# One shift row instead of eight in the score operand, and the v projections of four batches moved into the attention of batch 0

**Trace summary.** One profiled execution on the slowest core, in us unless ns is written; L12 is line 12 of the kernel. 1 busy time (PEld: TensorE's weight loads), 2 busy tenths in 40 slices (PEclk: granted clock), 3 DMA queues, 4 the chain that ended last, 5 costly groups with the idle time before them and its releaser, 6 DMA issues.

```text
span 1281.8 us, 20476 instructions
## 1 busy us (share of the span) xinstructions
PE 1228.8 (96%) x8049; PEld 500.0 (39%) x8049; DVE 495.8 (39%) x1333; ACT 1119.0 (87%) x1074; POOL 79.0 (6%) x110
## 2 busy tenths in 40 slices
PE   8899999999999999999999999999999999999996
PEld 5422222323332322233223322332324666666674
DVE  4312003223231422233132323222233798788886
ACT  5699999999999999999999999999998464656554
POOL 1000000000000000000010000000000011011110
PEclk9999999999999999999999999999999999999999
DMA  7516104111311231041114103112201323333330
GB/s 245 181 50 173 30 30 130 36 38 52 124 40 47 61 106 39 29 137 35 57 56 116 39 29 118 49 38 96 63 14 66 117 106 141 149 126 110 143 140 25
DMA packets 48386, 108.25 MB, mean 84 GB/s; under 512 B 7456, under 2 KB 26784, under 8 KB 46240
## 3 DMA queue, kind: packets, MB, share of 16 engines
q1 hardware_dynamic: 47136, 102.72, 24.5%
q10 hardware_dynamic: 1152, 4.19, 1.0%
HBM read 73.08 MB, written 33.82 MB: 83 GB/s over the span
## 4 chain that ended last, share of the span: by engine, by line
PE 48%; ACT 31%; issue 12%; DVE 6%; POOL 2%; DMA 2%; ACTq 0%; POOLq 0%; DVEq 0%
ACT p_sb L937 28%; PE psum L860 19%; PE psum L256 11%; PE psum L1097 5%; PE psum L1122 3%; PE psum L1126 2%; PE psum L334 2%; DVE act_h L1250 2%; POOL rstd L1075 1%; PE psum L868 1%; PE psum L594 1%; DVE h_lo L1258 1%; ACT o_t L1198 1%; DVE st L624 1%; ACT act_h L1218 1%
## 5 line engine op out<-in xcount | busy, mean ns | idle before, releaser
L937 ACT ACTIVATE p_sb<-psum 128x1536 f32<-128x1536 f32 (+1 forms) x683 | 919.7, 1614 | 4.5 <-POOL neg_half L576 3.4
L860 PE MATMUL psum<-p_sb,v_w 128*32 128x512 f32 x4096 | 546.7, 606 | 0.1
L256 PE MATMUL psum<-q_sb,k_sb 32*128 32x512 f32 x2048 | 344.3, 495 | 27.0 <-ACT p_sb L937 24.4
L256 PEld LDWEIGHTS psum<-q_sb,k_sb 32*128 32x128 f32 x2048 | 128.4, 181 | 495.3 <-ACT p_sb L937 483.6
L974 DVE COPY o_sb<-psum 128x512 f32<-128x512 f32 x64 | 44.2, 691 | 353.1 <-PE psum L860 353.1
L1097 PE MATMUL psum<-parts,w_hi 128*128 128x512 f32 x384 | 149.3, 470 | 0.0
L860 PEld LDWEIGHTS psum<-p_sb,v_w 128*32 128x32 f32 x4096 | 80.6, 108 | 126.7 <-issue 125.0
L1218 ACT ACTIVATE act_h<-psum 128x512 f32<-128x512 f32 x128 | 74.1, 603 | 39.2 <-PE psum L1097 39.0
L977 DVE RECIPROCAL r_sb<-psum 128x16 f32<-128x16 f32 x64 | 16.5, 257 | 219.4 <-PE psum L868 219.4
L1097 PEld LDWEIGHTS psum<-parts,w_hi 128*128 128x128 f32 x384 | 70.9, 188 | 42.7 <-issue 30.6
L1097 PE MATMUL psum<-parts,w_lo 128*128 128x512 f32 x192 | 75.7, 394 | 0.0
(11 more groups left out here) (113 smaller groups left out, 860.1 us busy)
## 6 DMA issues: line engine op xcount, KB each, us to landing
q_sb<-q_rows SPq DMA_DIRECT2D x32, 512.0 KB, 3.7
qk_all<-comb_rows SPq DMA_DIRECT2D x8, 2048.0 KB, 7.2
q_rows<-parts SPq DMA_DIRECT2D x24, 512.0 KB, 5.0
k_rows<-parts SPq DMA_DIRECT2D x24, 512.0 KB, 5.0
k_sb<-k_rows SPq DMA_DIRECT2D x128, 96.0 KB
q_sb<-comb_rows SPq DMA_DIRECT2D x8, 1024.0 KB, 4.8
k_sb<-comb_rows SPq DMA_DIRECT2D x8, 1024.0 KB, 6.9
x_sb<-in_xT ACTq DMA_DIRECT2D x8, 512.0 KB, 6.2
```

The source lines that it names most:

```text
L256: mm = pe.matmul(psum[:, i % (2 * TRIPLE)], k_sb[rows, u, t * P:(t + 1) * P].bitcast(F32R), q_sb[rows, u, c * NC:(c + 1) * NC].bitcast(F32 ...
L860: mm = pe.matmul(psum[32 * j:32 * j + 32, 6 + o % 2], v_w[:, u, t, j, :], p_sb[:, (first_unit + j) % P_RING, :], start=(t == 0), stop=(t = ...
L937: act.activation(p_sb[:, at:at + len(units), :], psum[:, bank:bank + len(units), :], ACT.Exp).then_inc(exps, 1)
```

**Starting point.**

- time, median of 3: 1284.33 us (1282.79 to 1284.73)
- profiled execution: time, span: 1283.45 us, 1281.8 us
- TensorE busy: 1228.8 us (96%)
- ScalarE busy: 1119.0 us (87%)
- VectorE busy: 495.8 us (39%)
- GpSimd busy: 79.0 us (6%)
- moved by DMA: 108.25 MB, mean 84 GB/s

**Computes.**

```python
qkv = jnp.einsum('bnc,cd->bnd', x, w_qkv)          # x: 8 x 1024 x 128, w_qkv: 128 x 384
q, k, v = (qkv[0], qkv[1], qkv[2])                 # 16 heads of 8
q = q * scale
attn = jnp.einsum('bhnd,bhmd->bhnm', q, k)
attn = jax.nn.softmax(attn, axis=-1)
out = jnp.einsum('bhnm,bhmd->bhnd', attn, v)
x = _layernorm(x + out @ w_proj + b_proj)
x = _layernorm(x + ffn(x))                         # shared silu FFN and 8 gated experts
```

**Patch.** Two things change. The sum of a head's 8 bound rows, which TensorE makes in any case, is now copied out of PSUM by VectorE (`make_shift`) and stored as one row of the head, with one zero row beside it, instead of the 8 rows. `q_rows` has 26 rows a head instead of 32; the rows of `q_sb` that no load writes are zeroed once by GpSimd, and a load of `q_sb` is four transfers instead of one. The shift of a batch is stored one batch later in SyncE's stream. And the projection makes v of batches 0, 5, 6 and 7 only; v of batches 1 to 4 is made in the eight windows w of batch 0's attention, half a batch in each (`late_v` on TensorE, `take_late_v` on VectorE), from halves of x that GpSimd's queue loads again (`load_half`). The load of x for batch n+2 then waits for the k and q matmuls of batch n where there are no v matmuls.

```diff
+LATE_V = (1, 2, 3, 4)
...
         def load_q(sp, g, u):
-            sp.dma_start(q_sb[:, u], q_rows[bass.ds(g * GROUP, GROUP)].rearrange(
-                "h r n -> (h r) n")).then_inc(q_in[u], 16)
+            if g < 2:
+                sp.wait_ge(q_zero, 1)
+            for j in range(GROUP):
+                sp.dma_start(q_sb[ROWS * j:ROWS * j + SHIFT + SHIFTS, u],
+                             q_rows[bass.ds(g * GROUP + j, 1)].rearrange("h r n -> (h r) n")).then_inc(q_in[u], 16)
...
                     for u in range(2):
-                        sp.wait_ge(bound_out, count(it, 2, u + 1))
-                        sp.dma_start(q_rows[bass.ds((it * 2 + u) * HEADS, HEADS), SHIFT:ROWS, :],
-                                     bound[:, u].bitcast(F32)).then_inc(shift_stored[u], 16)
+                        if not first or u:
+                            store_shift(it * 2 + u - 1)
...
+                def store_shift(n):
+                    sp.wait_ge(shift_made, n + 1)
+                    sp.dma_start(q_rows[bass.ds(n * HEADS, HEADS), SHIFT:SHIFT + SHIFTS, :],
+                                 row_shift[:, n % 2].bitcast(F32)).then_inc(shift_stored[n % 2], 16)
...
-                        wait(pe, v_out, count(it, 2, u))
-                        for t in range(NT):
-                            mm = pe.matmul(v_ps[:, t], x_sb[:, u, t * P:(t + 1) * P], w_sb[:, 2 * C:3 * C],
-                                           start=True, stop=True)
-                        mm.then_inc(v_mm, 1)
+                        if it * 2 + u not in LATE_V:
+                            pe.wait_ge(w_v_in, 16)
+                            wait(pe, v_out, v_made(it * 2 + u))
+                            for t in range(NT):
+                                mm = pe.matmul(v_ps[:, t], x_sb[:, u, t * P:(t + 1) * P], w_v[:],
+                                               start=True, stop=True)
+                            mm.then_inc(v_mm, 1)
...
                 def load_x(it, u):
-                    wait(act, v_mm, count(it, 2, u - 1))
+                    n = it * 2 + u - 2
+                    if n in LATE_V:
+                        act.wait_ge(qk_mm, 2 * n + 2)
+                    elif n >= 0:
+                        act.wait_ge(v_mm, v_made(n + 1))
...
-                    wait(act, shift_stored[u], count(it, 16, 0))
                     wait(act, bound_mm, count(it, 2, u - 1))
...
                         bounds(it, u)
-                        act.wait_ge(v_mm, count(it, 2, u + 1))
+                        if it * 2 + u in LATE_V:
+                            continue
+                        act.wait_ge(v_mm, v_made(it * 2 + u + 1))
...
             def vector_project(dve):
+                dve.memset(row_shift[:].bitcast(F32), 0.0).then_inc(row_zero, 1)
+                dve.wait_ge(row_zero, 1)
...
+                def make_shift(n):
+                    wait(dve, shift_stored[n % 2], n // 2 * 16)
+                    dve.tensor_copy(row_shift[:, n % 2, 0], b_ps[0:HEADS]).then_inc(shift_made, 1)
...
             def gpsimd_project(pool):
+                pool.memset(q_sb[:], 0.0).then_inc(q_zero, 1)
...
+                def load_half(w):
+                    if w >= 2:
+                        pool.wait_ge(late_mm, w - 1)
+                    at = (LATE_V[0] * CH + w) * NC
+                    pool.dma_start(x_halves[w % 2][:], xT[:, at:at + NC]).then_inc(half_in[w % 2], 16)
...
+                def late_v(w):
+                    pe.wait_ge(half_in[w % 2], 16 * (w // 2 + 1))
+                    pe.wait_ge(o_norm, w)
+                    for t in range(CT):
+                        mm = pe.matmul(psum[:, 6 + (w + 1) % 2, t * P:(t + 1) * P], x_halves[w % 2][:, t * P:(t + 1) * P],
+                                       w_v[:], start=True, stop=True)
+                    mm.then_inc(late_mm, 1)
...
-                            if off == turn_off + TRIPLE and not first:
-                                front(b, w)
+                            if off == turn_off + TRIPLE:
+                                if first:
+                                    late_v(w)
+                                else:
+                                    front(b, w)
...
-                            if off == 0 and w > 0 and not first:
-                                bank_taken(b, w - 1)
+                            if off == 0 and w > 0:
+                                if first:
+                                    pe.wait_ge(late_out, w)
+                                else:
+                                    bank_taken(b, w - 1)
...
-                    if k in (1, 2):
-                        act.wait_ge(shift_stored[k - 1], B // 2 * 16)
+                    if k in (2, 4):
+                        act.wait_ge(shift_stored[k // 2 - 1], B // 2 * 16)
...
+                def take_late_v(w):
+                    n, c = LATE_V[w // CH], w % CH
+                    dst = va[:, n + 1].rearrange("p (g t d) -> p g t d", g=HEADS // GROUP, t=NT)[:, :, c * CT:(c + 1) * CT]
+                    dve.wait_ge(late_mm, w + 1)
+                    dve.tensor_copy(dst, psum[:, 6 + (w + 1) % 2].rearrange("p (t g d) -> p g t d", t=CT, d=GROUP * D)).then_inc(late_out, 1)
```

More of the change, by code:

```diff
@@ L103, in seq_postln_moe_kernel @@
     K_ORDER = (HI, HI, LO)
-    q_rows = nc.dram_tensor("q_rows", [B * HEADS, ROWS, N], F32, kind="Internal").ap()
+    SHIFTS = 2
+    q_rows = nc.dram_tensor("q_rows", [B * HEADS, SHIFT + SHIFTS, N], F32, kind="Internal").ap()
     k_rows = nc.dram_tensor("k_rows", [B * HEADS, SHIFT, N], F32, kind="Internal").ap()
@@ L148, in seq_postln_moe_kernel @@
         turned = sb("turned", [C, NC])
+        w_v = sb("w_v", [C, C])
+        x_half = sb("x_half", [C, NC])
+        x_halves = (turned, x_half)
+        half_in = [sem(f"half_in{i}") for i in range(2)]
+        w_v_in = sem("w_v_in")
+        late_mm = sem("late_mm")
+        late_out = sem("late_out")
         u1 = sb("u1", [P, CT, C])
@@ L193, in seq_postln_moe_kernel @@
         k_ones = sem("k_ones")
+        q_zero = sem("q_zero")
         hi_out = sem("hi_out")
@@ L236, in load_k, with v_made @@
                              k_rows[bass.ds(g * GROUP + j, 1)].rearrange("h r n -> (h r) n")).then_inc(k_in[u], 16)
+        def v_made(n):
+            return sum(b not in LATE_V for b in range(n))
         UNITS = ITS * STEPS * GROUP
@@ L252, in scores_of @@
                 if j == 0 and c == 0 and t == 0:
-                    pe.wait_ge(q_in[u], 16 * (it + 1))
+                    pe.wait_ge(q_in[u], K_LOADS * (it + 1))
                     pe.wait_ge(k_in[u], K_LOADS * (it + 1))
@@ L266, in seq_postln_moe_kernel @@
         with ExitStack() as ctx:
-            w_sb = sb("w_sb", [C, 3 * C], ctx=ctx)
+            w_sb = sb("w_sb", [C, 2 * C], ctx=ctx)
             x_sb = sb("x_sb", [C, 2, N], ctx=ctx)
@@ L272, in seq_postln_moe_kernel @@
             bound = sb("bound", [C, 2, N], F32R, ctx=ctx)
+            row_shift = sb("row_shift", [HEADS, 2, SHIFTS, N], F32R, ctx=ctx)
+            row_zero = sem("row_zero")
+            shift_made = sem("shift_made")
             head_f = sb("head_f", [C, HEADS], ctx=ctx)
@@ L282, in seq_postln_moe_kernel @@
             bound_mm = sem("bound_mm")
-            bound_max = sem("bound_max")
+            b_seen = sem("b_seen")
             b_step = sem("b_step")
@@ L300, in sync_project @@
             def sync_project(sp):
-                sp.dma_start(w_sb[:], w_qkv).then_inc(w_in, 16)
+                sp.dma_start(w_sb[:], w_qkv[:, 0:2 * C]).then_inc(w_in, 16)
+                sp.dma_start(w_v[:], w_qkv[:, 2 * C:3 * C]).then_inc(w_v_in, 16)
                 def body(it, first, last):
                     for u in range(2):
-                        sp.wait_ge(bound_out, count(it, 2, u + 1))
-                        sp.dma_start(q_rows[bass.ds((it * 2 + u) * HEADS, HEADS), SHIFT:ROWS, :],
-                                     bound[:, u].bitcast(F32)).then_inc(shift_stored[u], 16)
+                        if not first or u:
+                            store_shift(it * 2 + u - 1)
                         if first and u == 0:
@@ L318, in body @@
                             load_q(sp, 1, 1)
+                def store_shift(n):
+                    sp.wait_ge(shift_made, n + 1)
+                    sp.dma_start(q_rows[bass.ds(n * HEADS, HEADS), SHIFT:SHIFT + SHIFTS, :],
+                                 row_shift[:, n % 2].bitcast(F32)).then_inc(shift_stored[n % 2], 16)
                 unrolled(B // 2, body)
+                store_shift(B - 1)
             def tensor_project(pe):
@@ L351, in bound_sums @@
                     pe.wait_ge(bound_out, count(it, 2, u + 1))
-                    wait(pe, bound_max, count(it, 2, u))
+                    wait(pe, shift_made, count(it, 2, u))
                     for c in range(CH):
@@ L362, in tensor_project @@
                     pe.matmul(psum[:, 0], ident[:], qk_all[:, 0, 0, 0:NC], start=True, stop=True)
```

(75 more changed lines are left out.)

**After the run.** The kernel needs nearly the same time, 0.22% more.

| | before | after |
|---|---|---|
| time, median of 20 runs each | 1284.03 us (1281.77 to 1286.92) | 1287.23 us (1284.69 to 1289.09) |
| span of the profiled execution | 1281.8 us | 1284.2 us |
| granted clock in it | 0.997 | 0.993 |

The ratio is 1.0022, 95% interval 1.0016 to 1.0029: the kernel became 3.2 us slower by the medians, where 6 us faster was forecast.

The account below looks back on a forecast made before the run. TensorE was taken to pace the projection where x is in time, DMA its middle, with the load of x the new limit there, and ScalarE busy throughout the attention. Sum: 1284.3 - 6.5 + 0.5 = 1278.3 us, between 1273.5 and 1283.

Parts of the forecast that it names:

- Batch 5 starts 6 us earlier, as a load of x takes 6 us, and the batches behind it keep their 5.68 us: Projection: two batches take about 1.3 + 6 + 3.9 = 11.2 us; batch 5 starts 6 us earlier, later batches keep 5.68.
- batch 3, forecast at 3.9 us: Projection: without their v matmuls, batches 1 to 4 would run at 3.9 us each, but for the loads of x.
- the 6.5 that the sum had taken off: Whole kernel: the 6.5 us gain subtracted from 1284.3 us, before 0.5 us was added for the attention.
- two batches take a load and 5 us: Projection: 1.3 us until the load of x starts, 6 us load, 3.9 us batch; about 11.2 us, 5.6 a batch.
- Each batch stores 384 KB less, which takes 1.2 us of DMA time away: Projection: shift stores of 128 KB instead of 512 at 328 GB/s save 1.2 us a batch, some 5 us of waiting.
- The moved v matmuls are 32 of 0.11 us, 3.6 us, and fit into TensorE's spare 6% of the attention beside at most 0.5 us: Attention: 3.6 us of late v matmuls fit beside TensorE's 18.83 busy of 20 us, costing at most 0.5 us.
- 4 x 1.78 = 7.1 us off the projection: Projection: v matmuls of four batches leave the path, 7.1 us of the 12 us removed, most of one half not coming.
- The way to a slower kernel that the prediction named: Each late v delays scores about 1 us in eight windows and x loads eat the gain: 1290 us; slower, chance 0.04.

**Why the prediction was wrong.**

**The main cause: what the projection no longer computes hardly shortened it, because its batches were waiting for DMA transfers, above all while the attention's first loads of k and q run; and the v matmuls cost time where they were moved to.** The forecast was 6 us faster (1278.3 us), measured were 3.2 us more (1287.23 against 1284.03 us, ratio 1.0022). With the four batches' v moved and the 8 bound rows stored as before, the ratio is 1.0021; with one row stored and no v moved it is 0.9995. So it is the moved v that makes the kernel slower. With the first loads of k and q put behind the loads of x, and all else as in the changed kernel, the ratio is 0.9988, and the last bound sums of the projection start 5.2 us earlier.

**Batch 5 starts 6 us earlier, as a load of x takes 6 us, and the batches behind it keep their 5.68 us: the step that failed.** Batch 5 started 3.2 us earlier (36.44 against 39.63 us), batch 6 only 0.9 us (44.53 against 45.41, 8.1 us behind batch 5 and not 5.68), and the first exp 0.6 us.

- For batch 5 the load took 6.2 us, near the forecast's 6, but it was issued late: batch 3, forecast at 3.9 us, took 5.7, with its k matmuls at half clock.
- For batch 6 the load itself was the miss. It was issued at 35.00 us into the loads of `q_sb` and `k_sb`, some 800 KB each, and took 9.5 us. In the kernel before, too, the loads of batches 3 to 6 had taken 7.0, 8.3, 7.1 and 7.5 us; 6.2 us is the median of all eight.

With the loads of k and q moved, the loads of x in this stretch took 3.7 to 4.0 us, batch 5 started 6.4 us earlier than in the kernel before (33.20), batch 6 at 39.45, where the forecast comes to 39.3, and the last bound sums 5.8 us earlier (51.72 against 57.51), near the 6.5 that the sum had taken off. The mechanism was in the prediction (a load starts only when its buffer is free; two batches take a load and 5 us), but the price of the load was not taken from the transfers that stand beside it.

**Each batch stores 384 KB less, which takes 1.2 us of DMA time away: mis-sized.** From 20 to 40 us the DMA moved 243 GB/s instead of 328, a quarter less, but was busy for 89% instead of 96% of the time, so about 1.4 us came free in 20 us, not 1.2 a batch. Bytes alone did not set what these transfers cost. The Trainium skill ("DMA: Bandwidth & Descriptors", section on why a DMA increments its semaphore by 16) says that a transfer is spread over the largest number of engines up to 16 that divides the outermost dimension of both its sides: as an estimate by this rule of the Trainium skill, the new `q_sb` load of 26 rows would use 13 engines with 2 rows each, four of them the same 8 rows for an engine as the old load of 128 rows. The fall of the rate at a nearly unchanged busy share is of this kind; no trace here shows which engine carried what.

**The moved v matmuls are 32 of 0.11 us, 3.6 us, and fit into TensorE's spare 6% of the attention beside at most 0.5 us: mis-sized by a factor of more than two.** The forecast itself took 4 x 1.78 = 7.1 us off the projection for the same matmuls: 8 tiles of v are 16 pieces of 0.11 us in the trace. A moved v of half a batch is 4 tiles, 8 pieces, and took 1.09 us in the chain, 8.7 us in all eight windows. A window of batch 0's attention is 14.2 us of exps; TensorE was busy for 12.96 of them before and for 14.20 now, so it became the limit, and every kernel with all of the moved v lost 1.3 to 2.0 us there behind the eighth exp, the one with the row alone nothing. With three quarters of the matmuls left out in six windows nothing was lost between the 51st and the 91st exp, where the changed kernel lost 1.1 us.

**What the forecast didn't have: the clock.** TensorE's waits for x of 3.1 and 2.6 us were followed by half clock, at which k matmuls took 3.67 and 3.35 us instead of 1.98. The Trainium skill ("TensorE: Matmul & The Clock Gate", section on how oscillation bites in real kernels) says that TensorE, when it waits long for a DMA, starts the next stretch at the lower clock; the trace agrees. What that costs depends on what comes behind it. In the changed kernel little of it arrived: with idle matmuls in the two waits the clock stayed up, but the load of batch 6 still took 9.2 us and the batch started at 44.63 us instead of 44.53 (of batch 5 that run says nothing, as the idle matmuls themselves ran until its start). With the v moved and the 8 rows stored as before, batch 5 took 8.7 us instead of 5.8, though the x of batch 6 was there 2.0 us ahead of its end, and the first exp came 2.1 us later than in the kernel before.

At the start of the attention it cost too. At half clock TensorE takes 2.6 us for an exp's scores and eight of the matmuls that weigh v, instead of 1.4, and ScalarE needs 1.36 for an exp. The profiled execution of the changed kernel loses 1.6 us over eight exps there, with the half clock lasting until 9.7 us behind the first exp instead of 6.7. In all eight profiled kernels the loss (0 to 3.2 us) rises with this time (6.7 to 12.8 us). The pair that was profiled may make it look larger than it mostly is: the kernel before was profiled at a granted clock of 0.997, and the median of its 58 timed runs beside the experiments is 0.995, where the changed kernel has 0.992. What makes the stretch longer was not isolated and stays open.

**The sum.** By the profiled executions: first exp 0.6 us earlier instead of 6.5 (5.9 us missed), 1.6 us lost at the start of the attention and not forecast, 1.3 us instead of 0.5 in batch 0 (0.8 missed). That is 8.3 of the 8.4 us between the forecast change of the span (6.0 us less) and the measured one (2.4 us more). The three pieces are those of this pair of executions; another pair would divide the difference otherwise, as two profiled kernels with the very same projection had their first exps 1.0 us apart. The way to a slower kernel that the prediction named (the moved v holds up the scores, the loads of x eat the gain, 1290 us) was right in kind and got too small a chance, 0.04. In size only its second half came true, nearly in full; the moved v held up the exps by some 1.3 us in all and not by 1 us in each window.

**What to carry to other kernels.**

Work taken off an engine shortens a loop only if the engine was the last to arrive in it: before moving compute away, look at what the next buffer's load competes with at that moment, transfer by transfer, and move the transfers first (here the change cost 0.22%, and a single line that reordered loads gave 0.34%). Count the pieces of a matmul in the trace, not in the source, before calling it small against another engine's slack. A few per cent of idle time of an engine in a stretch are its slack for that stretch alone: 1.09 us was added to a window of 14.2 us in which 12.96 were busy, and TensorE became the limit. Work filled into a wait to hold the clock must end before the wait would: here it ran 2.3 us past the landing that it waited for.

**What the runs showed of the hardware.**

- The DMA engines can be about 90% busy at quite different rates: 254 GB/s with the one row stored and no v moved, 243 in the changed kernel, and 328 GB/s at 96% in the kernel before, all from 20 to 40 us. A 512 KB load of x took 3.9 us from issue to landing beside little traffic and 9.5 us when issued into sixteen loads of about 100 KB and the shift stores.
- A store of 128 KB from 16 partitions took 3.3 us at the median beside little traffic and 8.3 us beside the same sixteen loads, where a load of four times its size took 6.2 and 9.5 us.
- Idle matmuls held the clock (1.00 instead of 0.84 of full speed between 20 and 40 us), and the load of the batch behind took 9.2 us (9.5 without them) all the same. Behind the next wait, of 2.2 us, the clock was half again.
- At the start of the attention the half clock lasted until 6.7 to 12.8 us behind the first exp in eight profiled kernels, and the later it ended, the more the first eight exps lost, 0 to 3.2 us.
